# Moving one group of mixing products behind the next scan inputs, in the first unit of each chunk

**Profile.** How to read it: one execution, slowest core, us unless ns; L and a number is a source line. 1 busy time by engine, 2 the same in 40 slices (tenths; PEclk the granted TensorE clock), 3 DMA queues, 4 the chain that set the end, 5 groups by cost and what they waited for, 6 DMA issues and landing times.

```text
span 1986.4 us, 46968 instructions
## 1 busy us (share of the span) xinstructions
PE 1707.7 (86%) x14448; PEld 1252.4 (63%) x14448; DVE 1844.9 (93%) x3078; ACT 1580.7 (80%) x4189; POOL 1570.9 (79%) x1282
## 2 busy tenths in 40 slices
PE   4888888888899889988899889988899988888995
PEld 3556655655666666665666666665666666665894
DVE  4899999997999999998999999998899999997776
ACT  5888888878888888878888888878788888884454
POOL 1898999885788888876788888876788888884574
PEclk8999999989999999989999999989899999998998
DMA  2000000000000000000000000000000000005113
GB/s 55 1 1 0 0 0 0 0 0 1 1 0 0 0 0 0 0 0 1 2 0 0 0 0 0 0 0 1 1 0 0 0 0 0 0 0 180 37 51 93
DMA packets 25810, 21.25 MB, mean 11 GB/s; under 512 B 6166, under 2 KB 22316, under 8 KB 25740
## 3 DMA queue, kind: packets, MB, share of 16 engines
q1 hardware_dynamic: 22988, 14.74, 2.5%
q0 software_dynamic: 2752, 5.64, 1.1%
HBM read 15.46 MB, written 4.92 MB: 10 GB/s over the span
## 4 chain that ended last, share of the span: by engine, by line
PE 37%; DVE 14%; ACT 11%; issue 8%; POOL 6%; DVEq 1%; DMA 0%; POOLq 0%; SPq 0%; ACTq 0%
PE ups L1469 13%; DVE hring L958 7%; POOL gring L403 6%; PE yps L1446 6%; PE mm L1409 4%; ACT U L482 3%; PE ups L1823 3%; ACT nrm L558 2%; ACT decay L540 2%; PE mm L1401 2%; DVE hring L968 2%; PE ups L1475 1%; PE mm L1839 1%; DVE xD L852 1%; PE mm L1426 1%
## 5 line engine op out<-in xcount | busy, mean ns | idle before, releaser
L403 POOL TENSOR_TENSOR gring<-hring,crep 128x1024 f32<-128x1024 f32 x576 | 1363.8, 2368 | 232.5 <-DVE hring L968 149.7
L482 ACT ACTIVATE U<-v,Bn 128x256 f32<-128x256 f32 x2176 | 896.4, 498 | 0.0
L958 DVE TENSOR_TENSOR_SCAN hring<-decay,hcar,ups 128x512 f32<-128x512 f32 x663 | 793.2, 1256 | 16.0 <-PE ups L1469 16.0
L1469 PE MATMUL ups<-ident,U 128*128 128x128 f32 x4608 | 731.2, 285 | 17.5 <-ACT U L482 5.5
L1469 PEld LDWEIGHTS ups<-ident,U 128*128 128x128 f32 x4608 | 553.7, 150 | 228.5 <-issue 153.5
L968 DVE TENSOR_TENSOR_SCAN hring<-decay,hcar,ups 128x256 f32<-128x256 f32 x978 | 661.8, 724 | 31.5 <-PE ups L1469 15.6
L1446 PE MATMUL yps<-gring,sel 128*32 128x256 f32 x4608 | 373.6, 397 | 116.8 <-POOL gring L403 114.2
L1446 PEld LDWEIGHTS yps<-gring,sel 128*32 128x32 f32 x4608 | 91.7, 109 | 220.1 <-POOL gring L403 175.6
L1409 PE MATMUL mm<-imix,yT 128*128 128x256 f32 x544 | 129.0, 380 | 0.0
L1475 PEld LDWEIGHTS ups<-ident,hcaT 72*128 72x128 f32 x816 | 126.0, 195 | 0.0
L1475 PE MATMUL ups<-ident,hcaT 72*128 (+1 forms) x816 | 116.3, 212 | 0.0
(11 more groups left out here) (262 smaller groups left out, 2103.0 us busy)
## 6 DMA issues: line engine op xcount, KB each, us to landing
decay<-in_We SPq DMA_DIRECT2D x12, 384.0 KB, 7.2
decay<-in_We SPq DMA_DIRECT2D x12, 192.0 KB, 6.8
gring<-y_rows SPq DMA_DIRECT2D x8, 256.0 KB, 4.9
xmid<-in_hidden SPq DMA_DIRECT2D x8, 128.0 KB, 3.2
h_rows<-U SPq DMA_DIRECT2D x4, 256.0 KB, 3.7
out<-xmid SPq DMA_DIRECT2D x8, 128.0 KB, 1.9
U<-h_rows,nx POOLq DMA_INDIRECT x43, 2.8
y_rows<-U,nx POOLq DMA_INDIRECT x43, 2.4
```

The source lines that it names most:

```text
L403: nc.gpsimd.tensor_tensor(gring[:, g % 4, :, :], hring[:, g % 4, :, :], crep[:, b, q:q + 1, :].to_broadcast([128, 4, T]), ALU.mult).then_i ...
L482: last = A(U[:, q, tt, :, 32 * n:32 * n + 32], v[:, b, tt, :].rearrange("p (k d) -> p k d", k=8), ACT.Copy, scale=Bn[:, b, tt, 4 * q + n:4 ...
L958: V.tensor_tensor_scan(hring[:, g % 4, 2 * k:2 * k + 2, :].rearrange("p j t -> p (j t)"), decay[:, tile // 2, b, :, :].rearrange("p j t -> ...
L1469: last = MM(ups[:, bank, at:at + 128], U[:, q, tt, 4 * blk + j, :], ident[:, :], start=True, stop=not state, is_transpose=True, skip_group ...
```

**Starting point.**

| | before |
|---|---|
| median of 3 runs | 1988.94 us |
| lowest, highest | 1985.5, 1990.69 us |
| profiled execution, its own time | 1988.17 us |
| its span in the profile | 1986.4 us |
| VectorE busy | 1844.9 us (93%) |
| TensorE matmuls busy | 1707.7 us (86%) |
| ScalarE busy | 1580.7 us (80%) |
| GpSimd busy | 1570.9 us (79%) |
| mean granted TensorE clock | 0.973 |

**Reference program.**

```python
def fp_step(y_prev):
    x_tilde = (x - y_prev) @ W_mix.T + y_prev
    bc = _shift1(y_prev) @ W_bc.T
    Bt = bc_normalize(B0 + bc[..., :D_STATE])
    Ct = bc_normalize(C0 + bc[..., D_STATE:])
    y = _selective_scan(x_tilde, delta, A, Bt, Ct, D)
    return layer_norm(y)
y0 = jnp.zeros_like(x)
y_star = jax.lax.fori_loop(0, FP_ITERS, lambda i, y: y + STEP * (fp_step(y) - y), y0)
y = fp_step(y_star)
```

**Patch.** The helper `mix` is dissolved. In the first unit of each chunk, `mix_x` and `mix_bc` stay at (4, 2), and the eight matmuls of `mix_y` stand at (5, 2): behind the inputs of the sixth group (number 5) and the reduction of the fourth (number 3), ahead of the inputs of the seventh. The loop over the other units is as it was; it already has B and C's product and the mixing at different places.

```diff
-            def mix(vu, b):
-                mix_x(b)
-                mix_bc(vu, b)
-                mix_y(vu, b)
-
...
                 def mix1():
                     pe.wait_ge(decay_ok, c * 16 + 16)
                     pe.wait_ge(y_zero, c + 1)
                     pe.wait_ge(setup_dve, 4)
-                    mix(c * UC + 1, 1)
+                    mix_x(1)
+                    mix_bc(c * UC + 1, 1)
...
-                                 (3, 2): [delta_banks(15)], (4, 2): [mix1],
+                                 (3, 2): [delta_banks(15)], (4, 2): [mix1], (5, 2): [lambda: mix_y(c * UC + 1, 1)],
```

**Forecast.** The prediction took TensorE's order to bound VectorE where the change acts. It summed 1.6 to 2.6 us and three times 0.7 to 1.0 to 3.7 to 5.6 us saved, all passed on: 1984.5 us, range 1980.5 to 1988.5.

**After the run.** The kernel now needs 0.56% less time.

The changed kernel takes 1975.64 us (median of 5 runs, 1974.58 to 1979.21) against 1988.94 us before (median of five as well), 13.3 us less by the medians. The measured ratio is 0.9944, with a 95% interval of 0.9933 to 0.9956, that is 11.1 us less (8.8 to 13.3). In two later comparisons the kernel before took 1986.64 and 1985.69 us, and beside the latter the changed kernel took 1974.23. The prediction was 1984.5 us, with a range of 1980.5 to 1988.5. The profiled execution took 1974.58 us, its span is 1972.7 us and the mean granted clock 0.982 (before 0.973).

What follows compares the result with a forecast made beforehand.

Steps and rivals of the forecast that it cites:

- I take the other two chunks to be the same: Third and fourth chunk, first unit: assumed like the first two, where VectorE idles 2.08 us for the sixth group's inputs.
- The gain of chunks two to four by the order alone: Sixth group's inputs start about 1.6 us earlier in each first unit; 0.7 to 1.0 us gained per chunk.
- The limit named: Chunks two to four: ScalarE's copy of carried states, behind TensorE's transposes, comes only about 0.6 us sooner.
- The first chunk, put at 1.6 to 2.6 us,: No carried-state copy, so the whole 1.6 us; up to 1 us more if the replication stays at 2.4 GHz.
- No new wait for the mixed x: Mixed x comes about 1.7 us later, about 503.5 us in the second chunk, before VectorE reaches v.
- The way to a slower kernel,: Moved idle stretches bring the lower clock to the replication in chunks two to four, 2.4 us each; about 1992 us.

**Why the prediction was wrong.**

**The main cause.** The measured ratio stands for 11.1 us, and two effects make them, both shown by runs. The order: VectorE waited 0.30 us instead of 2.08 for the sixth group's inputs in each chunk. The clock: TensorE idled 1.6 to 1.8 us before the replication of C in place of 2.5 to 3.6, and in the third and fourth chunk it then stayed at 2.4 GHz, where the kernel before had 1.2 GHz (half clock).

Their sizes are read in one stretch of each chunk, from GpSimd's first product of the chunk to the fifth of its second unit. The four stretches together took 160.64 us before (159.86 in a second profile) and 150.95 in the changed kernel. With the idle time before the replication filled with transposes, both kernels ran them at full clock: 154.91 us in the old order and 149.22 in the new. So the order gave 5.7 us. Half clock cost the kernel before 5.7 us in one profile and 5.0 in the other, and the changed kernel 1.7: 3.2 to 4.0 us gained. With the products issued at both places, so that VectorE's wait of 2.08 us was back while the clock stayed up, the kernel took 1982.39 us: 4.2 us less than the kernel before (2.2 to 6.2), which the order cannot have given, and 7.0 more than the changed kernel with transposes (1975.35 us). The 1.3 us between 7.0 and 5.7 is ScalarE's wait for the carried states.

The medians split the gain otherwise: the transposes alone took the kernel before from 1986.64 to 1979.18 us (4.8 to 10.7 us by the interval), and the order another 3.8, to 1975.35. Each stretch is read from one execution, and half clock elsewhere in the kernel moves as well. That there are two effects is shown; their sizes are not settled closer than this, 3.8 to 5.7 us for the order at full clock.

**"I take the other two chunks to be the same": the step that failed.** They had the same wait, but not the same clock. Only the first two chunks had been looked at; the first showed half clock at the replication and the second did not. In the third and fourth the replication took 1.94 us, and the two stretches 40.30 and 42.33 us against 39.16 in the second. The prediction gave the clock up to 1 us, in the first chunk alone, and put 0.7 to 1.0 us on each of the other three; these gained 0.3, 2.5 and 4.5 us (0.3, 3.1 and 3.1 by the second profile of before), the second chunk so little for a new piece of half clock, told below. The trace of before held these rows. All four stretches gained 9.7 us, where the prediction's sum had 3.7 to 5.6.

**The gain of chunks two to four by the order alone** was 39.16 - 37.83 = 1.33 us each at full clock, above the 0.7 to 1.0 us forecast. The limit named was there: ScalarE's copy of the carried states waits 0.71 us for TensorE's transposes in the changed kernel. Its size was off. VectorE's scans came 1.78 us sooner, not 1.6. The copy came 1.0 us sooner, not 0.6, counted from the start of the mixing (6.46 us against 7.44), since TensorE reached the transposes earlier than forecast; and behind scans that came 1.78 us sooner GpSimd lost only 0.4 again.

**The first chunk, put at 1.6 to 2.6 us,** gained 2.41 us (38.85 to 36.44): 1.8 of order, the rest of clock. There half clock was shortened and not avoided, the replication taking 1.45 us for 1.94.

**No new wait for the mixed x** held: in the changed kernel VectorE takes v at 500.17 us in the second chunk, right behind the reciprocal and without a wait.

**The way to a slower kernel,** half clock brought to the replication in chunks two to four at 2.4 us each, did not happen. Two of these chunks had it there already, and the change took it away. The price varied: half clock cost the stretches of the kernel before 1.4 us in the first chunk, 1.1 or 1.8 in the third and 3.2 or 1.8 in the fourth. It did move to a place where there was none once, at 511.6 us in the second chunk, at 1.0 us (38.82 against 37.83 with transposes), and not at the replication.

**What stays open.** 3.9 us of the difference between the first two profiles, and 1.0 us with the second profile of before, lie in the rest of the chunks and in the passages between them, where the change moved nothing and the prediction had put nothing. What was found there is half clock as well. Near the end of the second and third chunk the granted clock over 16 us was 0.68 in both before and 0.79 and 0.89 in the changed kernel, whose rest of these chunks is 1.1 and 1.5 us shorter; at one passage, half clock cost 1.68 us in one profile of the kernel before and was absent in the other. Whether the change makes these parts faster on average, or they fell so, was not separated.

**What to carry to other kernels.**

Where an engine waits on TensorE's queue, moving work whose result is wanted later behind the work that is waited for can give back the whole wait, until the next engine in the chain becomes the limit: in the first chunk 1.78 us less of wait gave 1.77 us at full clock, in the others 1.33. Look for that engine in the same rows. When TensorE has idle stretches near the point where its clock falls, price every change by what it does to them, and read all repetitions of the place before saying what one costs: one idle length of 2.47 us was followed by full clock in one chunk and by half in two.

**What the runs showed of the hardware.**

- After the same 2.47 us of idle TensorE, the granted clock was at its upper level in one chunk and at the lower in two of one execution, and the eight transposes behind it took 1.06 or 1.94 us. After the changed kernel's 1.6 us it was up in the three chunks that had it. With 16 transposes in the stretch, which left 0.73 us idle in the second chunk, it was up in all four.
- Two executions of the kernel before differed by 1.4 us in one stretch and 1.7 us in one passage, through half clock. The Trainium skill, in "TensorE: Matmul & The Clock Gate", Part 1, says that the gate's watching is not tied to the kernel's start, so that the slow matmuls of one kernel vary from run to run. The kernel before agrees; the changed kernel's two profiles, on two occasions, had their half clock at the same places.
- The kernel with the eight products issued at both places did about 2 us more of matmuls in each chunk's first unit than the kernel before (eight of them took 1.99 us), with VectorE's wait of 2.08 us unchanged, and was faster by 4.2 us: here idle TensorE time cost more than busy TensorE time.
